# Mask pieces and second-copy pieces issued by ScalarE, laid out in one stretch, and constants moved

## The edit

The masks' and the natural copy's loads move from SyncE's program to ScalarE's. ScalarE issues the piece that stood behind chunk `at` at the head of its step `at - 3`. On the host, each of these pieces is laid out as one contiguous block. The later constants are loaded behind chunk 5 instead of 3 and taken up by TensorE and VectorE at step 6 instead of 4, on TensorE now ahead of that step's first layer; the first group's penalty moves from step 5 to 6. On VectorE the rest units' weights (memset and four copies) are made before the second layer's bias, and the picking weights before the shift.

```diff
--- before.py
+++ after.py
@@ -72,7 +72,8 @@
 NATURAL_STEP = 3
 NATURAL_FROM = 12
 
-LAST_CONSTANTS_AT = 4
+LAST_CONSTANTS_AT = 6
+LATER_AFTER = 5
 T1BUF = 4
 SCORE_LAG = BATCH + 2
 PARTS_BUF = 3
@@ -155,7 +156,7 @@
 
 def penalties_at(step):
 
-    if step == 5:
+    if step == LAST_CONSTANTS_AT:
         return [0]
     if step == 2 * BATCH:
         return [1, 2]
@@ -338,37 +339,12 @@
                     sp.wait_ge(pooled, ((i - XBUF) // BATCH + 1) * BATCH * CHUNK)
                 sp.dma_start(xs[:, i % XBUF, :, :].rearrange("d u l -> d (u l)"), xT[i, :, :]).then_inc(x_in[i % XBUF], 16)
 
-            def load_masks(p):
-                if p < MASK_BUF:
-                    sp.wait_ge(mask_zeroed, p + 1)
-                else:
-
-                    sp.wait_ge(unshifted, MASK_GROUPS * (p - MASK_BUF + 1))
-                first = MASK_GROUPS * p
-                for c in range(TILES):
-                    sp.dma_start(valid_i[TILE * c:TILE * c + USED_ROWS, p % MASK_BUF, :, :].rearrange("p g l -> p (g l)"),
-                                 masks[USED_ROWS * c:USED_ROWS * (c + 1), first * L:(first + MASK_GROUPS) * L]).then_inc(in_mask[p], 16)
-
-            def load_natural(n, half, piece):
-
-                first, rows = sum(LOADED[:half]), LOADED[half]
-                users = LAST_USERS // NATURAL_PIECES
-                at = ((n * 2 + half) * LAST_USERS + piece * users) * D
-                source = (n * LAST_USERS + piece * users) * D
-                sp.dma_start(natural_sb[0:rows, at:at + users * D],
-                             natural[first:first + rows, source:source + users * D]).then_inc(in_natural[n], 16)
-
             for i in range(CHUNKS):
                 load_x(i)
-                n, left = divmod(i - NATURAL_FROM, NATURAL_STEP)
-                if left == 0 and 0 <= n < TENSOR_GROUPS * 2 * NATURAL_PIECES:
-                    load_natural(n // (2 * NATURAL_PIECES), n // NATURAL_PIECES % 2, n % NATURAL_PIECES)
                 if i == 2:
                     sp.dma_start(mid_sb[:, :], mid).then_inc(in_mid, 16)
-                if i == 3:
+                if i == LATER_AFTER:
                     sp.dma_start(later_sb[:, :], later).then_inc(in_later, 16)
-                if i in MASK_AFTER:
-                    load_masks(MASK_AFTER.index(i))
 
             sp.wait_ge(pooled, WIDENED)
             sp.dma_start(outT, pooled_sb[:, :]).then_inc(stored, 16)
@@ -468,7 +444,33 @@
                 act.wait_ge(turned_mm, n + 1)
                 nc.scalar.activation(weights_t[:, n, :, :].rearrange("p h u -> p (h u)"), turned_of(n), ACT.Copy).then_inc(turned, 1)
 
+            def load_masks(p):
+                if p < MASK_BUF:
+                    act.wait_ge(mask_zeroed, p + 1)
+                else:
+
+                    act.wait_ge(unshifted, MASK_GROUPS * (p - MASK_BUF + 1))
+                first = TILES * USED_ROWS * p
+                for c in range(TILES):
+                    act.dma_start(valid_i[TILE * c:TILE * c + USED_ROWS, p % MASK_BUF, :, :].rearrange("p g l -> p (g l)"),
+                                 masks[first + USED_ROWS * c:first + USED_ROWS * (c + 1), :]).then_inc(in_mask[p], 16)
+
+            def load_natural(n, half, piece):
+
+                rows = LOADED[half]
+                users = LAST_USERS // NATURAL_PIECES
+                first = NATURAL_PIECES * (n * sum(LOADED) + sum(LOADED[:half])) + piece * rows
+                at = ((n * 2 + half) * LAST_USERS + piece * users) * D
+                act.dma_start(natural_sb[0:rows, at:at + users * D],
+                             natural[first:first + rows, :]).then_inc(in_natural[n], 16)
+
             for i in range(STEPS):
+                at = i + AHEAD - 1
+                if at in MASK_AFTER:
+                    load_masks(MASK_AFTER.index(at))
+                n, left = divmod(at - NATURAL_FROM, NATURAL_STEP)
+                if left == 0 and 0 <= n < TENSOR_GROUPS * 2 * NATURAL_PIECES:
+                    load_natural(n // (2 * NATURAL_PIECES), n // NATURAL_PIECES % 2, n % NATURAL_PIECES)
                 if "X" in PLAN[i]:
                     exponentials(counted(i, "x"))
                 if i == NEAR:
@@ -522,21 +524,21 @@
                                         ALU.add, ALU.mult).then_inc(bias1_set, 1)
             for b in range(MASK_BUF):
                 nc.vector.memset(valid_i[:, b, :, :], 0).then_inc(mask_zeroed, 1)
+            nc.vector.memset(w2_rest[:, :, :, :], 0.0).then_inc(w2_zeroed, 1)
+            dve.wait_ge(w2_zeroed, 1)
             dve.wait_ge(in_mid, 16)
+            for c in range(BATCH):
+                nc.vector.tensor_copy(w2_rest[:, :, c, REST * c:REST * (c + 1)], w2_rows[:, :, TILE:H2]).then_inc(w2_rest_set, 1)
             dve.wait_ge(const_mm, 1)
             nc.vector.tensor_scalar(bias2[:, :], const_ps[:, 0:2], 0.25, None, ALU.mult).then_inc(bias2_set, 1)
-            nc.vector.memset(w2_rest[:, :, :, :], 0.0).then_inc(w2_zeroed, 1)
-            dve.wait_ge(w2_zeroed, 1)
-            for c in range(BATCH):
-                nc.vector.tensor_copy(w2_rest[:, :, c, REST * c:REST * (c + 1)], w2_rows[:, :, TILE:H2]).then_inc(w2_rest_set, 1)
 
             def last_constants():
 
                 dve.wait_ge(in_later, 16)
+                nc.vector.tensor_scalar(w3_pick[:, 0, :], pick[:, 0, :], w3_main, None, ALU.mult).then_inc(w3_set, 1)
+                nc.vector.tensor_scalar(w3_pick[:, 1:, :], pick[:, 1:, :], w3_rest, None, ALU.mult).then_inc(w3_set, 1)
                 dve.wait_ge(shift_mm, 1)
                 nc.vector.tensor_copy(shift[:, :], const_ps[:, 2:3]).then_inc(shift_set, 1)
-                nc.vector.tensor_scalar(w3_pick[:, 0, :], pick[:, 0, :], w3_main, None, ALU.mult).then_inc(w3_set, 1)
-                nc.vector.tensor_scalar(w3_pick[:, 1:, :], pick[:, 1:, :], w3_rest, None, ALU.mult).then_inc(w3_set, 1)
                 nc.vector.tensor_copy(user_sel[:, :, :],
                                       user_rows.rearrange("p (u a) -> p u a", a=1).broadcast_to([128, PART_ROWS, 128])
                                       ).then_inc(user_sel_set, 1)
@@ -804,12 +806,12 @@
             for i in range(STEPS):
                 if i == 0:
                     constants_for_first()
+                if i == LAST_CONSTANTS_AT:
+                    constants_from_later()
                 if i < CHUNKS:
                     first_layer(i)
                 if i == SECOND_CONSTANTS_AT:
                     constants_for_second()
-                if i == LAST_CONSTANTS_AT:
-                    constants_from_later()
                 g = scores_at(i)
                 if g is not None and i != CHUNKS:
                     scores(g)
@@ -909,11 +911,14 @@
                 for t in range(PARTS):
                     at = USED_ROWS * k + PART_ROWS * t
                     rows[at:at + CHUNK, g] = masks[c, g * BATCH + k]
-        natural = np.zeros((sum(LOADED), USERS - WIDENED, D), np.float32)
-        natural[0:L] = behaviors[c].reshape(USERS, L, D)[WIDENED:].transpose(1, 0, 2)
+        by_position = np.zeros((sum(LOADED), USERS - WIDENED, D), np.float32)
+        by_position[0:L] = behaviors[c].reshape(USERS, L, D)[WIDENED:].transpose(1, 0, 2)
+        by_position = by_position.reshape(sum(LOADED), TENSOR_GROUPS, NATURAL_PIECES, LAST_USERS // NATURAL_PIECES * D)
+        natural = np.concatenate([by_position[sum(LOADED[:half]):sum(LOADED[:half + 1]), n, piece]
+                                  for n in range(TENSOR_GROUPS) for half in range(2) for piece in range(NATURAL_PIECES)], axis=0)
         q = queries[c].T
-        mine = dict(natural=natural.reshape(sum(LOADED), (USERS - WIDENED) * D), xT=behaviors[c].transpose(0, 2, 1), early=np.concatenate([q[:, 0:Q_NEAR], w1, b1_cols], axis=1), mid=mid,
-                    masks=rows.reshape(TILES * USED_ROWS, GROUPS * L), later=np.concatenate([q[:, Q_NEAR:], later[:, C_PICK:]], axis=1))
+        mine = dict(natural=natural, xT=behaviors[c].transpose(0, 2, 1), early=np.concatenate([q[:, 0:Q_NEAR], w1, b1_cols], axis=1), mid=mid,
+                    masks=rows.reshape(TILES * USED_ROWS, MASK_PIECES, MASK_GROUPS * L).transpose(1, 0, 2).reshape(-1, MASK_GROUPS * L), later=np.concatenate([q[:, Q_NEAR:], later[:, C_PICK:]], axis=1))
         per_core.append({f"in_{name}": np.ascontiguousarray(mine[name]) for name in _ORDER})
 
     nc = bacc.Bacc("TRN2", target_bir_lowering=False, num_devices=1)
```

## The computation

```python
q = jnp.broadcast_to(queries[:, None, :], (B, L, twoD))          # B 2048, L 200, twoD 128
feats = jnp.concatenate([q, user_behaviors, q - user_behaviors, q * user_behaviors], axis=-1)
h = jax.nn.sigmoid(jnp.einsum('blf,fh->blh', feats, w1) + b1)     # 80 units
h = jax.nn.sigmoid(jnp.einsum('blh,hk->blk', h, w2) + b2)         # 40 units
scores = jnp.einsum('blk,ko->blo', h, w3) + b3
scores = jnp.where((masks != 0)[:, :, None], scores, NEG_LARGE)
attn = jax.nn.softmax(scores, axis=1)
return jnp.sum(attn * user_behaviors, axis=1)
```

## Baseline

| what | value |
|---|---|
| time, median of 3 runs | 152.31 us (151.79 to 152.6) |
| time of the profiled execution | 153.35 us |
| its span on the slowest core | 151.6 us (the eight cores: 148.0 to 151.6) |
| TensorE busy | 144.8 us, 96% |
| VectorE busy | 118.3 us, 78% |
| ScalarE busy | 117.8 us, 78% |
| GpSimd busy | 117.6 us, 78% |
| ScalarE idle before first-layer tanh, until TensorE's first layer | 21.0 us in 31 waits |
| ScalarE idle before the main units' tanh, until TensorE | 5.3 us in 16 waits |
| first wait of TensorE for x | 1.2 us |
| DMA queue of SyncE | 12496 packets, 30.90 MB, 72.0% of 16 engines |
| later constants, from issue to landing | 8.5 us |
| granted TensorE clock | 1.0 nearly throughout |

### Profiler output for the unedited kernel

How to read it: one execution, slowest core, us unless ns; L and a number is a source line. 1 busy time by engine, 2 the same in 40 slices (tenths; PEclk the granted TensorE clock), 3 DMA queues, 4 the chain that set the end, 5 groups by cost and what they waited for, 6 DMA issues and landing times.

```text
span 151.6 us, 7684 instructions; the slowest of 8 cores (148.0 to 151.6 us)
## 1 busy us (share of the span) xinstructions
PE 144.8 (96%) x3032; PEld 91.7 (61%) x3032; DVE 118.3 (78%) x594; ACT 117.8 (78%) x342; POOL 117.6 (78%) x158
## 2 busy tenths in 40 slices
PE   6697999999899999999999999999999999999993
PEld 2365776656566667566655666666666666666672
DVE  7906646699697979889797979989797979799640
ACT  3077799888699888779789788888699888888821
POOL 1999656989798997979799897989898898982000
PEclk9999999999999999999999999999999999999999
DMA  4999868979968789677987878878787769750010
GB/s 119 198 288 262 227 193 210 291 216 238 282 192 263 238 221 231 211 226 177 292 230 238 221 207 292 249 236 217 231 244 231 221 197 280 202 164 4 4 32 9
DMA packets 12532, 31.39 MB, mean 207 GB/s; under 512 B 1736, under 2 KB 2632, under 8 KB 12496
## 3 DMA queue, kind: packets, MB, share of 16 engines
q1 hardware_dynamic: 12496, 30.90, 72.0%
HBM read 30.76 MB, written 0.13 MB: 204 GB/s over the span
## 4 chain that ended last, share of the span: by engine, by line
PE 92%; DMA 3%; DVE 2%; issue 1%; SPq 0%; DVEq 0%
PE bank L652 47%; PE bank L680 15%; PE bank L665 13%; PE bank L769 5%; PE bank L714 4%; PE bank L718 4%; DMA xs<-in_xT 3%; PE bank L747 2%; DVE w_rest L531 1%; PE bank L692 1%; PE bank L696 0%; PE bank L730 0%; PE bank L778 0%; DVE w_rest L528 0%; SPq L330 0%
## 5 line engine op out<-in xcount | busy, mean ns | idle before, releaser
L484 ACT ACTIVATE t<-bank,bias 128x200 f32<-128x200 f32 x256 | 88.6, 437 | 21.1 <-PE bank L652 21.0
L652 PE MATMUL bank<-xs,wx 128*32 128x200 f32 (+1 forms) x1536 | 80.6, 340 | 1.3 <-DMA xs<-in_xT 1.2
L593 DVE SCALAR_TENSOR_TENSOR xs<-xs,bank 128x200 f32<-128x200 f32 x224 | 65.5, 356 | 3.5 <-PE bank L769 3.4
L652 PEld LDWEIGHTS bank<-xs,wx 128*32 128x32 f32 (+1 forms) x1536 | 48.0, 107 | 30.7 <-issue 17.3
L415 POOL TENSOR_TENSOR wx<-wx_raw,w_xbc 128x320 f32<-128x320 f32 x63 | 55.3, 878 | 6.1 <-PE bank L652 1.3
L405 POOL TENSOR_TENSOR wx_raw<-early_sb,later_sb 128x320 f32<-128x320 f32 x48 | 34.8, 725 | 0.0
L680 PE MATMUL bank<-t,w_rest 128*32 128x200 f32 x496 | 28.4, 333 | 1.4 <-DVE w_rest L531 0.9
L665 PE MATMUL bank<-t,mid_sb 128*32 128x400 f32 x248 | 26.8, 499 | 0.0
L434 ACT ACTIVATE t<-bank,bias 128x400 f32<-128x400 f32 x31 | 18.7, 605 | 5.3 <-PE bank L665 5.3
L680 PEld LDWEIGHTS bank<-t,w_rest 128*32 128x32 f32 x496 | 17.2, 110 | 7.3 <-DVE w_rest L531 1.3
L387 POOL TENSOR_SCALAR part<-rest,later_sb 128x200 bf16<-128x200 f32 x14 | 11.0, 783 | 9.3 <-DVE rest L577 9.3
(11 more groups left out here) (59 smaller groups left out, 85.4 us busy)
## 6 DMA issues: line engine op xcount, KB each, us to landing
xs<-in_xT SPq DMA_DIRECT2D x64, 400.0 KB, 5.0
natural_sb<-in_natural SPq DMA_DIRECT2D x8, 256.0 KB, 5.7
natural_sb<-in_natural SPq DMA_DIRECT2D x8, 160.0 KB, 4.6
valid_i<-in_masks SPq DMA_DIRECT2D x32, 18.8 KB
later_sb<-in_later SPq DMA_DIRECT2D x1, 204.5 KB, 8.5
early_sb<-in_early SPq DMA_DIRECT2D x1, 194.0 KB, 2.6
mid_sb<-in_mid SPq DMA_DIRECT2D x1, 112.5 KB, 7.6
out<-pooled_sb SPq DMA_DIRECT2D x1, 112.0 KB
```

The lines of the kernel that those rows point to most:

```text
L484: last = nc.scalar.activation(t1[:, i % T1BUF, j, :], z1_of(i, n)[:, m * L:(m + 1) * L], ACT.Tanh, bias=bias1[:, j, i:i + 1], scale=0.5)
L593: nc.vector.scalar_tensor_tensor(x_of(u), x_of(u), 1.0, wide_of(q)[c][:, m * L:(m + 1) * L], ALU.mult, ALU.mult, accum_out=pooled_sb[:, u: ...
L652: last = nc.tensor.matmul(z1_of(i, n)[at:at + units, m * L:(m + 1) * L], wx[:, i % WBUF, j, h:h + units], x_of(i * CHUNK + j), start=True, ...
```

## On the chip

New time over old: 1.0456, so slower.

The changed kernel is slower: a median of 160.0 us against 152.45 us before, ratio 1.0456 with a 95% interval of 1.0401 to 1.0511. Applied to 152.3 us that is 159.2 us, outside the range of 150.6 to 157.6 us. (The ratios of this document leave out slow executions, those over 1.5% above the fastest of their kernel among them, so they are not the quotients of the medians beside them; the traced execution of the changed kernel, 160.48 us at a granted clock of 1.0 on all cores, is such a one.)

What follows compares the result with a forecast made beforehand. TensorE was taken to bound the kernel, busy 144.8 of 151.6 us. Sum: 152.3 - 1.4 (start) + 0.4 (later constants) + 3.5 (mask lumps) = 154.8 us, 8 times in 10 between 150.6 and 157.6 us.

Steps and rivals of the forecast that it cites:

- The hole at the start: TensorE's early wait for the second layer's rest-unit copies on VectorE; making them before the bias was to win about 1.4 us.
- 0.4 us for the later constants: Constants asked for two chunks later, needed at step 6, took 8.5 us to land; a new wait was charged 0.4 us.
- An issue holds ScalarE about as long as SyncE: Issuing times assumed on ScalarE: 0.43 us per natural piece, 1.83 us per four-issue mask piece; some 25 us in sum.
- The way to the other side that was named: DMA issues cost ScalarE far less than 0.43 us or hide beneath tanhs; only the start's gain remains, 151.1 us.
- Some 0.5 us of the lump beside a running tanh: Where ScalarE passes from second-layer to first-layer tanh, about 0.5 us of the four mask issues runs beside the former.
- 1.0 us of room on TensorE's side: The next banks and second layer were to leave some 1.0 us before TensorE waits for the delayed first-layer tanh.
- Seven times 0.5 us, 3.5 us in all: Loss left from mask lumps on ScalarE: 0.3 to 0.9 us each, taken as 0.5 us, seven times.
- a lump of 2.85 us near the start: Longest time four mask issues were said to hold their issuer, up to 2.85 us, against the usual 1.83 us.
- The natural pieces hide in ScalarE's waits: Natural-piece issues moved to ScalarE, 0.43 us each, were expected mostly to disappear in that engine's waits.
- The layout gives nothing: Laying each piece out in one stretch alters no row length on the chip's side, so it was given no gain.

## Review

### Why the prediction had the direction right and the size wrong

The main cause of the measured outcome: ScalarE issues a mask piece as four DMAs in a row, at the head of a step whose tanhs TensorE needs soonest, and seven such lumps stop TensorE for 7.9 us a core. Less the 1.2 us won at the start that is 6.7 us; measured were 6.9 us (1.0456 of the time before), where the prediction had 2.5. With the issues spread one to a step the kernel took 0.9959 of the time before, with the masks' issues put back to SyncE 0.9928, with each lump moved behind the tanhs of its step 1.0052.

- **The hole at the start, 1.4 us to be won, less 0.4 us for the later constants: right in sum.** With masks and natural pieces back on SyncE and only layout and constants changed, the kernel took 0.9918 of the time before: 1.2 us (0.6 to 1.9), against the 1.0 us forecast. The traces of that kernel have the first layer of step 4 start 1.3 us earlier in the mean of the cores, near the 1.4 us. Of the 0.4 us charged for the later constants no wait of TensorE shows in the trace of its slowest core; the interval is too wide to say more.
- **An issue holds ScalarE about as long as SyncE: right.** The prediction took 1.83 us for a lump from SyncE's queue; ScalarE's ordinary lumps took 1.55 to 1.75 us. The Trainium skill, page "Perfetto Trace Analysis", section "DMA Instruction — HWDGE (DVE, Sync)", says that the sequencer is free for the next instruction only at the end of the profiled span of such an issue; the trace agrees, the next tanh starting 0.10 us after the fourth issue's end. The way to the other side that was named, issues that cost ScalarE far less than SyncE, did not come. (Its 151.1 us is a slip: 152.3 - 1.4 is 150.9, and with the 0.4 us 151.3.) The Trainium skill, page "DMA: Bandwidth & Descriptors", section "Issuing engines are not separate DMA queues", calls the issuing time usually small beside the transfer; so it was here for a natural piece, 0.36 us against 4.6 to 5.2 us from issue to landing. Four issues of 0.44 us in a row still set the end, because they were spent on an engine that TensorE waits for.
- **Some 0.5 us of the lump beside a running tanh, then 1.0 us of room on TensorE's side: this step failed, by the room.** Beside the tanh ran 0.6 us, near what was taken. The room was read from the next first layer and the next second layer. The tightest reader is another one: the scores of the next step read the rest units' tanh, which stands behind the delayed tanhs in ScalarE's order and ended only 0.46 us before them. In the changed kernel they start 0.10 us after that tanh's end behind each of the 56 lumps. A lump therefore costs its length less 1.0 us, not less 1.5 (which would have left 0.3 us of the 1.83). That makes 0.69 us in the mean of the ordinary lumps, within the 0.3 to 0.9 us forecast but above the 0.5 us taken. With the lump moved behind that tanh, its length unchanged, all seven losses went and the time fell to 1.0052 of before; smaller losses, 2.2 us in sum, then stood some steps further on.
- **Seven times 0.5 us, 3.5 us in all: mis-sized; measured 7.9 us.** Beside the room, two terms were missing. In 15 of the 56 lumps of the eight cores one issue took 1.1 to 2.3 us instead of 0.4, and these lost 1.86 us each; such issues stand in the kernel before too (11 of its 256 mask issues took over 0.9 us, and the prediction named a lump of 2.85 us near the start), but the sum used the ordinary length alone. And twice a natural piece stands right behind a lump and adds its 0.4 us. Seven at 0.69 us (4.8), the slow issues' excess of 1.2 us on nearly two lumps a core (2.2) and the natural pieces' share (0.8) make 7.8 us of the 7.9. Of the 4.4 us that the forecast fell short here, the room thus has 1.3, the slow issues 2.2 and the natural pieces 0.8.
- **The natural pieces hide in ScalarE's waits: right except behind a lump.** With them left on ScalarE and the masks taken off it, nothing was lost (0.9928 of the time before; 0.9918 with both taken off). With the masks' lumps left and the natural pieces taken off, the kernel took 1.0217 of the time before, 3.6 us less than the full change, but its traced execution was only 1.7 us shorter, and the losses behind lumps only 1.4 us less. The interval is wide, 1.009 to 1.0343; the rest is open.
- **The layout gives nothing: right.** With the old layout and all else as in the change, the kernel took 1.0395 of the time before, with the same issue lengths.

### What to carry to other kernels

A DMA issue on a computing engine is priced by what stands behind it in that engine's order and by how soon another engine reads that, not by the engine's share of idle time: ScalarE had 34 us idle, 48 issues cost nothing when given out singly, and four in a row cost up to 2.4 us. Look for the reader with the least room among all results behind the issue, not only the next one, and put several issues after it, or give them out singly: 153.1 and 151.7 us here, against 159.2. And price issues by their slow cases too, for on the engine that feeds the busiest one each slow case was paid in full beyond the 1.0 us of room.

### What the runs showed of the hardware

- DMA issues on ScalarE run beside the tanh that stands ahead of them in the program: a first issue began at 70.71 us, 0.21 us before that tanh, and a second at 71.05 us, within the tanh of 70.92 to 71.53 us. Of two issues of 0.30 and 0.37 us at one step 0.14 us reached the next tanh, of a lump of four 1.71 us long 1.13 us.
- Mask issues on ScalarE, four in a row, take 0.38 us on core 4 and 0.44 us on core 7, and 0.31 us on every core when given out singly; ordinary lumps 1.55 to 1.58 us on cores 0, 2, 4 and 6 and 1.71 to 1.75 us on the odd cores, with the same program. A natural piece takes 0.43 us on SyncE and 0.33 to 0.39 us on ScalarE; the two layouts do not differ in it. No run tells why.
- A mask issue takes 0.9 to 2.4 us now and then: 11 of 256 on SyncE before, 15 of 256 on ScalarE in lumps, 2 of 256 on ScalarE singly. No run shows what it waits for.
